# Seventeen unread matrix products in TensorE's finish of a DLRM tower kernel

### What does this kernel compute?

```python
e = jnp.stack([tbl_f[ids[:, f]] for f in range(16)], axis=1)          # (1024, 16, 256)
xk = e
for i in range(3):
    z = jnp.einsum('bfe,bge->bfge', e, xk).reshape(B, 256, E).swapaxes(1, 2)
    z = relu(jnp.einsum('bcl,oc->bol', z, Ws[i]) + bs[i][None, :, None])
    z = jnp.sum(z, axis=-1)                                            # (1024, 16)
    xk = broadcast(z[:, :, None], (B, 16, E))
h = jnp.concatenate([z0, z1, z2, dense_ctx], axis=1)                   # (1024, 64)
h = jnp.maximum(h @ W_top1 + b_top1, 0.0)                              # 512
h = jnp.maximum(h @ W_top2 + b_top2, 0.0)                              # 256
y = h @ W_top3                                                         # (1024, 1)
```

### Which lines change?

A helper `keep_busy(n)` issues n float32 matrix products of the 128x128 identity with 256 columns of `w2` (128 rows), all into the PSUM tile `late_banks[2]`, which is `x_ps[3]`. No instruction reads these results. There are four calls in TensorE's finish, 17 products in all. No wait and no semaphore is changed.

```diff
+            def keep_busy(n):
+
+                for i in range(n):
+                    pe.matmul(late_banks[2][:, 0:H2], ident[:, :], w2[:, i % (H1 // P), :], start=True, stop=True)
+
             def finish(t, parity):
 
                 product_round(t, 5)
                 product_round(t, 6)
                 odd_round(t)
+                keep_busy(3)
                 turn_pt(t)
                 sum_z0(t)
                 top2(t - 2)
@@
                 turn_h(t - 1, 1 - parity, t)
                 top3(t - 2)
                 top1(t - 1)
+                keep_busy(8)
                 top2(t - 1)
+                keep_busy(4)
                 top3(t - 1)
+                keep_busy(2)
                 turn_h(t, parity, t)
                 top1(t)
                 top2(t)
```

### Where does the old version spend its time?

How to read it: one execution, slowest core, us unless ns; L and a number is a source line. 1 busy time by engine, 2 the same in 40 slices (tenths; PEclk the granted TensorE clock), 3 DMA queues, 4 the chain that set the end, 5 groups by cost and what they waited for, 6 DMA issues and landing times.

```text
span 310.6 us, 5690 instructions
## 1 busy us (share of the span) xinstructions
PE 239.4 (77%) x2107; PEld 111.5 (36%) x2107; DVE 281.1 (91%) x161; ACT 242.6 (78%) x728; POOL 246.7 (79%) x188
## 2 busy tenths in 40 slices
PE   0548896699488698788896898679868888896456
PEld 0423233233242135323542245223532254234345
DVE  0599999979999977999999999999999999998770
ACT  1324434269976969998998989998998898998893
POOL 5777788898888978898889988897889899963330
PEclk9957999799959899999999999999999999997867
DMA  3533321311332032212221033203221110000000
GB/s 87 163 101 109 111 70 44 94 37 35 85 87 69 3 102 71 71 32 58 80 87 51 20 91 93 77 0 88 68 84 37 49 56 0 2 4 1 2 0 1
DMA packets 9309, 18.02 MB, mean 58 GB/s; under 512 B 4553, under 2 KB 5121, under 8 KB 9282
## 3 DMA queue, kind: packets, MB, share of 16 engines
q0 software_dynamic: 6144, 16.79, 18.9%
q1 hardware_dynamic: 3138, 0.87, 1.4%
HBM read 17.64 MB, written 0.00 MB: 57 GB/s over the span
## 4 chain that ended last, share of the span: by engine, by line
PE 24%; ACT 23%; DVE 22%; issue 14%; POOL 14%; DMA 2%; DVEq 0%; ACTq 0%; POOLq 0%
ACT y L508 14%; PE acc L844 14%; POOL rows L328 11%; DVE prod L678 9%; DVE y L726 6%; DVE prod L681 5%; ACT xt L430 2%; POOL odd L355 2%; PE mlp L947 2%; ACT relu L449 2%; DMA rows<-in_tbl,idx 2%; PE x_ps L818 2%; PE x_ps L947 2%; ACT diag L439 2%; PE mlp L911 1%
## 5 line engine op out<-in xcount | busy, mean ns | idle before, releaser
L678 DVE TENSOR_TENSOR prod<-xt,x_ps 128x1024 f32<-128x1024 f32 (+10 forms) x48 | 156.7, 3310 | 3.0 <-ACT xt L430 3.0
L328 POOL DMA_INDIRECT rows<-in_tbl,idx x128 | 122.4, 956 | 35.6 <-issue 34.3
L844 PE MATMUL acc<-prod,w 128*32 128x512 f32 x896 | 112.9, 623 | 29.3 <-ACT relu L449 10.1
L508 ACT ACTIVATE y<-y,bias_all 128x256 f32<-128x256 f32 x232 | 114.6, 500 | 2.0 <-DVE y L726 1.8
L726 DVE TENSOR_TENSOR y<-p_ps,h 128x1792 f32<-128x1792 f32 (+3 forms) x34 | 62.5, 1853 | 4.8 <-ACT y L508 2.6
L818 PE MATMUL x_ps<-ident,rows 128*128 128x128 f32 x256 | 43.0, 300 | 23.7 <-DMA rows<-in_tbl,idx 19.0
L430 ACT COPY xt<-x_ps 128x512 f32<-128x512 f32 x64 | 36.9, 589 | 28.6 <-PE x_ps L818 28.5
L844 PEld LDWEIGHTS acc<-prod,w 128*32 128x32 f32 x896 | 27.3, 112 | 83.8 <-issue 72.2
L681 DVE TENSOR_TENSOR prod<-xt,x_ps 128x3072 f32<-128x3072 f32 (+2 forms) x16 | 53.5, 3376 | 0.0
L818 PEld LDWEIGHTS x_ps<-ident,rows 128*128 128x128 f32 x256 | 30.2, 152 | 50.3 <-issue 37.2
L346 POOL TENSOR_TENSOR prod<-xt 128x1024 f32<-128x1024 f32 (+1 forms) x18 | 48.0, 2690 | 0.1
(11 more groups left out here) (75 smaller groups left out, 152.0 us busy)
## 6 DMA issues: line engine op xcount, KB each, us to landing
rows<-in_tbl,idx POOLq DMA_INDIRECT x128, 2.7
w<-in_W_top SPq DMA_DIRECT2D x1, 512.0 KB
idx<-in_ids SPq DMA_DIRECT2D x8, 8.0 KB, 1.9
w<-in_W_top SPq DMA_DIRECT2D x1, 128.0 KB
h<-in_dense_ctx SPq DMA_DIRECT2D x8, 8.0 KB, 2.1
w_rows<-in_L_rec_Ws SPq DMA_DIRECT2D x1, 48.0 KB
bias_all<-in_L_rec_bs SPq DMA_DIRECT2D x1, 24.0 KB
vec_rows<-in_b_top SPq DMA_DIRECT2D x1, 2.0 KB
```

The source lines that it names most:

```text
L328: pool.indirect_dma_start(out=rows[:, f, :], out_offset=None, in_=tables[f], in_offset=bass.IndirectOffsetOnAxis(ap=idx[:, parity, f:f + 1 ...
L508: last = act.activation(y[:, half, :, i, :], y[:, half, :, i, :], ACT.Relu, bias=bias_all[:, o:o + 1], accum_out=h[:, parity, o:o + 1])
L678: dve.tensor_tensor(out_, a, b, ALU.mult).then_inc(dve_mult, 1)
L844: last = pe.matmul(acc[ACC_OF_BANK[k]][32 * c:32 * c + 32, 0:cols], weights[:, half, :], groups[c][:, :, half * P:(half + 1) * P], start=( ...
```

### How fast was the old version?

| what | value |
|---|---|
| time, median of 3 runs | 309.8 us (309.74 to 310.93) |
| profiled execution: its own time, its span | 312.47 us, 310.6 us |
| busy: VectorE, GpSimd, ScalarE, TensorE | 281.1, 246.7, 242.6, 239.4 us |
| chain that ended last: TensorE, ScalarE, VectorE | 24%, 23%, 22% of the span |
| TensorE's last round of the finish (`odd_round`) | 280.01 to 281.06 us |
| VectorE's sums of tile t-1 end | 286.19 us |
| ScalarE's first relu for `top2(t - 1)` starts, TensorE starts on it | 295.62, 296.78 us |
| last score copied to the output tile | 308.74 us, for 0.26 us |

### Did it help?

Change in run time: -0.59%.

The kernel after takes 309.22 us in the median of 20 executions (308.53 to 310.97); the kernel before, timed beside it, takes 310.77 us in the median of 20 (309.64 to 313.36). The ratio is 0.9941, 95% interval 0.9923 to 0.9959: faster by 0.6%, 1.55 us between the medians. The 309.8 us known before the change was the median of only three of these executions of before. Ten executions of the kernel after took 308.53 to 308.79 us, nine 309.64 to 309.87 us and one 310.97 us, so the median of 309.22 us lies in the gap between two groups.

The account below looks back on a forecast made before the run. The finish was taken as bound by a chain alternating between VectorE, ScalarE and TensorE, with TensorE links at half clock. Gains of 1.3 and 1.7 us less 0.6 us took 309.8 to 307.4 us, range 306.2 to 309.5 us.

Parts of the forecast that it names:

- first link: Transposes and fold at the start of the finish, after 2.65 us idle; claimed to shrink from 3.3 to about 1.8 us.
- Transposes and fold: Start of the finish: full clock shortens them from 3.3 to about 1.8 us; some 1.3 us reaches the first-layer scaling.
- The tower's end: Last tile: second layer drops from 3.23 to about 2.0 us, its neighbours give 0.5 us; 1.7 us gained.
- The last two products: Final two fillers take 1.0 us in 0.43 us of waiting, so 0.6 us lies on the chain.
- The sum of 2.4 us: Whole finish: 1.3 plus 1.7 less 0.6 us saved, taking 309.8 to 307.4 us.
- The feared way to slower: Eight fillers lose the clock, four behind take 4.1 us, end recovers nothing: about 312.5 us; slower by over 0.5% had 0.08.

### Why was the prediction right, and where its sum was off?

The prediction was right in direction, and its 307.4 us, range 306.2 to 309.5 us, holds the 309.22 us. It was too large in size: it forecast 2.4 us saved, and the medians of 20 executions each differ by 1.55 us (310.77 to 309.22 us), ratio 0.9941 (0.9923 to 0.9959). Of the 1.82 us between 307.4 and 309.22 us, 0.97 us is the starting point (309.8 us where 20 executions gave 310.77 us) and 0.85 us the saving. The size is known only roughly: the interval spans 1.3 to 2.4 us, and 309.22 us lies between two groups of executions, 308.5 to 308.8 and 309.6 to 309.9 us.

**The main cause.** The unread products keep TensorE occupied while the finish waits on ScalarE and VectorE, so its clock is more often granted at 2.4 GHz and not 1.2 GHz when the tower's last products, which are on the chain of waits, run. From the start of the last transposes to the end of the last score copy the kernel before took 25.29 and 24.90 us in two traces, the kernel after 22.75 us. The second layer of the last tile took 3.23 and 3.56 us in the traces of before and 2.05 us in that of after; it also took 2.05 us with the last two or the first three products left out, and 3.42 us with the first three alone. Over whole executions the mean granted clock was 0.967 in the median of 34 of the kernel before and 0.983 in that of 20 of the kernel after. It is the occupied time that counts: the same seventeen products with 16 columns in place of 256 left the second layers of the last two tiles at the half clock (3.78 and 3.68 us), a mean clock of 0.967, and a ratio of 1.0023.

**How the gain divides among the products is open.** Without the first three the stretch took 22.77 us in one trace and the fastest execution 308.55 us, the same as with them (308.53 us), so the eight and four around the second layer of tile t-1 can bring the whole gain in an execution whose first link is fast anyway. But the median was then 310.57 us, with no gain clear of the noise (ratio 0.9971, 0.994 to 1.0003); the first three alone gave 1.001, and the eight and four alone 0.9974 (0.9935 to 1.0013). Only all seventeen and the seventeen less the last two are clearly faster than before. The second layer of tile t-1, which went from 3.72 to 1.95 us, is not itself a gain: ScalarE's sums end after it at either clock.

**Transposes and fold: the prediction has 1.3 us gained, as one trace had it.** In the pair of profiles it was 1.38 us from the start of the transposes to the first-layer scaling (5.58 us before, 4.20 us after). But it is not a steady gain. A second trace of the unchanged kernel before, on another chip, had transposes and fold at full clock (1.84 us against 3.22 us) after nearly the same idle time, and then paid at the end: the last second layer took 3.56 us, and the third layer before it 1.01 us against 0.60 us. Its finish was only 0.39 us shorter. The first three products therefore look like insurance: with the other fourteen alone 6 of 12 executions took 311.22 us or more, at a mean granted clock of 0.972 to 0.978 where the faster six had 0.983 to 1.0, and with all seventeen none of 20 did. So those six had more time at the low clock; that it was at the first link is inferred, since no timeline of them is kept.

**The tower's end: the prediction has 1.7 us gained.** In the pair of profiles it was 1.60 us, from 5.86 to 4.26 us between the start of the last first layer and the end of the last score copy, of which the second layer gave 1.17 us (3.17 to 2.00 us on the chain) and the part of the first layer just ahead of it 0.40 us (0.85 to 0.45 us). In the other trace of before the same stretch was slower still, 6.70 us.

**The last two products: the prediction has 0.6 us lost.** Mis-sized: with them left out the finish took 22.34 us, so they cost 0.41 us, since the transpose behind them then follows without a delay. Leaving them out lowered the fastest execution from 308.53 to 308.11 us but not the median, 309.22 us with and without: 4 of 12 executions were in the fastest group without them, 10 of 20 with them. Whether they also guard the clock is open: with the eight and four alone one trace had the last second layer at the half clock (3.55 us), but with the first three kept as well it was at full clock (2.05 us), and one trace of each can't tell a rule from chance.

**The step that failed: taking the sum of one trace off the median.** The savings were read from an execution of 312.47 us and taken off a median of 309.8 us. The executions of the kernel before fall into groups: of 34 on one chip (a 35th took 316.13 us), 6 took 309.5 to 309.8 us, 16 took 310.5 to 311.0 us and 12 took 311.6 to 312.5 us. All of the first group had a mean granted clock of 0.972, the last group 0.939 to 0.962. The profiled one (312.47 us, 0.939) was of the slowest group. The sum of 2.4 us is right for the finish of a trace (25.29 or 24.90 less 22.75 gives 2.54 or 2.15 us), and wrong for the median, because not every execution has so slow a finish, and part of the spread comes from earlier. A round of products at about 105.5 us took 3.54 us in the first trace of before and 3.57 us in the second, 3.08 us in that of after, but 1.92 or 1.93 us in four of the variants, whose code is the same there. VectorE's wait for ScalarE behind that round, before its products at 112 to 114 us, was 1.74 us in the first trace of before and 0.23 us in that of the variant without the last two, and the last transposes begin at 282.3 to 282.9 us where the round was fast, in place of 283.5 to 283.7 us. The change does not touch that. Of the 20 executions of the kernel after, 10 took 308.5 to 308.8 us and 9 took 309.6 to 309.9 us, about the same 1.1 us apart. The 6 fastest executions of before, only 1 us above the fastest of after, must have had a shorter finish than either trace shows. An estimate from the traces: those on this chip had spans of 307.7 to 308.0 us, and every trace leaves 1.6 to 1.7 us behind the finish and begins it at 282.27 us or later, so their finish took at most about 24.1 us. No timeline of them is kept, so which part of it was fast and their share of the missing gain stay open.

**The feared way to slower** was eight products that do not hold the clock, so that the four behind them run at half clock and nothing of the end is recovered. The clock did fall during the eight: they took 5.41 us in the trace of after, where they took 3.72 us at full clock in that of the variant without the first three. It had risen again by 294 us, and the second layer behind them, about 0.2 us late, ran at full clock (1.95 us). The four took 1.89 us and were off the chain. That it rose in time is known for one execution, and nothing in the change makes sure of it; but none of 20 executions was slow enough for the feared case.

The Trainium skill, page "TensorE: Matmul & The Clock Gate", section "What's actually happening", says that the default is the throttled clock, that activity releases it, and that the window over which activity is watched runs freely and does not restart with the kernel. The traces agree with that in that two executions of one kernel had the 1.2 GHz level at different links of the finish. What the page says of activity does not by itself account for the fall at 290.3 us in the kernel after, with TensorE busy.

### What carries over to other kernels?

Where a latency chain of small matrix products comes back to TensorE after idle time, look at the granted clock of each link; unread products can hold it, if they occupy the engine for most of the wait (17 of 256 columns brought 0.6% here, 17 of 16 columns nothing) and end before the real work is released or where a later wait takes up the delay. Protecting one link can be worthless alone: with the first one protected, or fast by chance, the low clock was found at later links here. Judge the whole tail, from its first link to the end, and ask of each slow link whether it is on the chain at all; one here went from 3.72 to 1.95 us and gave nothing. Before taking a sum off a median, find out whether the profiled execution is a typical one; a second trace of the unchanged kernel would have shown here that the 1.2 GHz stretches move. Where the times fall into groups, give the groups beside the median.

### What did the runs show of the hardware that was not expected?

- The granted clock was at 1.2 GHz at one link in one execution and at 2.4 GHz at the same link in another, after the same idle time: 2.65 us in the trace of before (transposes and fold 3.22 us) and 2.65 us in the variant without the first three products (1.85 us).
- It also fell under full load. In the kernel after it was 0.51 of full from 290.3 to 293.75 us with TensorE busy throughout; from the transposes at 283.46 up to there its longest idle time was the 0.67 us before 288.09. In the kernel with only the first three products it stayed at 0.50 through the end of a second layer that ran unbroken from 293.96 to 297.74 us and was still there at 304 us, while the trace of before had it back at full by 301 us after a like piece of work (296.78 to 300.50 us).
- A product of 16 columns is far from a sixteenth of one of 256: eight took 1.96 us against 3.72 us, both at full clock.
